# Gate differences taken by GpSimd instead of ScalarE's bias, with units of a pass reordered

### What does this kernel compute?

```python
qkv = x @ W_qkv.T; z = x @ W_z.T; b_raw = x @ W_b.T; a_raw = x @ W_a.T
qkvc = silu(causal_conv4(qkv))            # q, k: 16 heads of 128; v: 32 heads
q, k = l2norm(repeat(q, 2)), l2norm(repeat(k, 2))
beta = sigmoid(b_raw)
g = -exp(A_log) * softplus(a_raw + dt_bias); decay = exp(g)
def step(state, inp):                     # over the 512 tokens
    state = state * d_t
    delta = (v_t - k_t @ state) * b_t
    state = state + outer(k_t, delta)
    return state, q_t @ state
y = rms_norm(o * silu(z)) * norm_w
out = y @ W_out.T
x = x + out                               # then cross attention and the feed-forward part
```

### What was edited?

GpSimd subtracts each token's own running sum from the clamped sums (`since_last`), and ScalarE takes one exponential over the four heads of a chunk in place of four with a bias. The first product of queries and keys stands before the last but one transpose of values; the last transpose of values stands before the second key projection; the third key projection is cut into four slices at other places; ScalarE, VectorE and the bank table follow that order. The product of queries and keys gets semaphores of its own. At the start, the gate rows and the norm weights are loaded before the convolution taps, and the norm weights are waited for later. In the preparation some semaphores are merged.

```diff
-        ("z", 3, "av"), ("tv", 1, "v"), ("pv", 3, "av"), ("tv", 2, "v"), ("qn", 0, "v"), ("qk", 0, "v"), ("qk", 1, "v"),
-        ("pk", 0, "av"), ("pk", 1, "av"), ("tv", 3, "v"), ("tk", 0, "v"), ("tk", 1, "v"),
+        ("z", 3, "av"), ("tv", 1, "v"), ("pv", 3, "av"), ("qk", 0, "v"), ("tv", 2, "v"), ("qn", 0, "v"), ("qk", 1, "v"),
+        ("pk", 0, "av"), ("tv", 3, "v"), ("pk", 1, "av"), ("tk", 0, "v"), ("tk", 1, "v"),
...
@@ sync
                 sp.dma_start(columns(0, 2 * KG), from_columns(g, 0, 2 * KG)).then_inc(sem("wk_in"), 16)
+                if i == 0:
+                    rows_of_gates(0)
+                    sp.dma_start(nw[:, :], normw).then_inc(sem("norm_in"), 16)
...
                 sp.dma_start(cw[:, i % 2, :, :].rearrange("p a n -> p (a n)"), convw[g]).then_inc(sem("cw_in"), 16)
-                if i == 0:
-                    rows_of_gates(0)
...
-                if i == 0:
-                    sp.dma_start(nw[:, :], normw).then_inc(sem("norm_in"), 16)
@@ tensor
                 projection(it, 7, every)
+                products(it, par, "qk", 0)
                 to_tokens(it, par, "tv", 2)
                 lower_32(it)
                 sums(it)
-                products(it, par, "qk", 0)
                 products(it, par, "qk", 1)
                 merge_32(it)
                 if not last:
                     projection(nxt, 0, every)
                 level_64(it, 0)
+                to_tokens(it, par, "tv", 3)
                 if not last:
                     projection(nxt, 1, every)
                 level_64(it, 1)
-                to_tokens(it, par, "tv", 3)
                 if not last:
                     to_tokens(nxt, par2, "tk", 0)
+                    projection(nxt, 2, (0,))
                 level_64(it, 2)
+                if not last:
+                    projection(nxt, 2, (1,))
                 at(pe, "X64", it, 2, 1)
                 was_read(pe, "v", it, "tv", HG - 1)
                 solve(it, 0)
                 if not last:
                     to_tokens(nxt, par2, "tk", 1)
-                if not last:
-                    projection(nxt, 2, front)
+                    projection(nxt, 2, (2,))
                 at(pe, "X64", it, 2, 2)
                 state_update(it, par, 0)
-                if not last:
-                    projection(nxt, 2, back)
                 was_read(pe, "v", it, "qk", 1)
                 within(it, 0)
+                if not last:
+                    projection(nxt, 2, (3,))
@@ scalar
             def exponential(it, par, c):
-                at(act, "cur", it, 1, 1)
-                at(act, "bounded", it, 2, c // 2 + 1)
-                for h in range(HG):
-                    last = act.activation(E[:, c, h, :], E[:, c, h, :], ACT.Exp, scale=-1.0,
-                                          bias=cur[:, par, GBLK, c, h:h + 1])
-                last.then_inc(sem("decays"), 1)
+                at(act, "since_last", it, NC, c + 1)
+                act.activation(E[:, c, :, :], E[:, c, :, :], ACT.Exp, scale=-1.0).then_inc(sem("decays"), 1)
...
-            act.wait_ge(sem("norm"), 1)
             last_tap(0, 0, 0, True)
...
                     ins.then_inc(sem("Y32"), 1)
+                if not last:
+                    exponential(nxt, par2, 0)
                 tanh_of_sum(it, 7)
+                if not last:
+                    exponential(nxt, par2, 1)
...
                 ins.then_inc(sem("Xm"), 1)
                 if not last:
-                    for c in range(2):
-                        exponential(nxt, par2, c)
                     last_tap(nxt, par2, 0)
...
                 if not last:
-                    exponential(nxt, par2, 2)
                     tanh_of_sum(nxt, 0)
-                    exponential(nxt, par2, 3)
                     last_tap(nxt, par2, 1)
...
                 if not last:
+                    exponential(nxt, par2, 2)
                     tanh_of_sum(nxt, 1)
-                    squares_of_keys(nxt, par2, 0)
                 at(act, "X64_full", it, 2, 2)
                 act.activation(Xm[0:64, pair(1), :, 64:128], levels[0:64, pair(1), :, :], ACT.Copy)\
                     .then_inc(sem("X64"), 1)
+                if not last:
+                    exponential(nxt, par2, 3)
+                    squares_of_keys(nxt, par2, 0)
@@ vector
                 values(it, par, 1)
+                attention(it, "qk", 0)
+                if not last:
+                    bounded(nxt, par2, 0)
                 conv(it, par, 7)
                 values(it, par, 2)
                 silu(it, par, 7)
                 weight_scale(it)
                 query_guard(it, par)
                 rounded_weights(it)
-                attention(it, "qk", 0)
                 attention(it, "qk", 1)
                 if not last:
-                    for c2 in range(2):
-                        bounded(nxt, par2, c2)
+                    bounded(nxt, par2, 1)
                     conv(nxt, par2, 0)
                     silu(nxt, par2, 0)
+                values(it, par, 3)
+                if not last:
                     conv(nxt, par2, 1)
-                values(it, par, 3)
@@ gpsimd
+            def since_last(it, par, c):
+                at(pool, "bounded", it, 2, c // 2 + 1)
+                pool.tensor_tensor(E[:, c, :, :], E[:, c, :, :], per_head(cur[:, par, GBLK, c, :]), ALU.subtract)\
+                    .then_inc(sem("since_last"), 1)
...
                 if not last:
                     gates(nxt, par2)
+                    for c in range(NC):
+                        since_last(nxt, par2, c)
                     for c in range(NC):
                         scaled(nxt, par2, c)
```

More of the change, by code:

```diff
@@ L104, in prepare @@
         s_tr, s_xts, s_ab, s_raw, s_store = (sem("a_" + n) for n in ("tr", "xts", "ab", "raw", "store"))
-        s_u, s_abs, s_exp, s_ln, s_na, s_sp, s_ea, s_b1, s_gate, s_cum, s_ec = (
-            sem("a_" + n) for n in ("u", "abs", "exp", "ln", "na", "sp", "ea", "b1", "gate", "cum", "ec"))
+        s_u, s_abs, s_exp, s_sp, s_ea, s_gate, s_cum, s_ec = (
+            sem("a_" + n) for n in ("u", "abs", "exp", "sp", "ea", "gate", "cum", "ec"))
         credited = (s_tr, s_xts, s_raw, s_store, s_ab, s_xln)
@@ L173, in _ @@
             dve.wait_ge(s_ea, 1)
-            dve.tensor_scalar(nega[:, :], nega[:, :], -1.0, None, ALU.mult).then_inc(s_na, 1)
-            dve.wait_ge(s_ln, 1)
+            dve.tensor_scalar(nega[:, :], nega[:, :], -1.0, None, ALU.mult).then_inc(s_sp, 1)
+            dve.wait_ge(s_ea, 2)
             dve.scalar_tensor_tensor(flat(soft), flat(u), 0.0, flat(absu), ALU.max, ALU.add).then_inc(s_sp, 1)
-            dve.wait_ge(s_sp, 1)
-            dve.wait_ge(s_na, 1)
+            dve.wait_ge(s_sp, 2)
             for b in range(B):
@@ L185, in _ @@
             dve.wait_ge(s_exp, B)
-            dve.tensor_scalar(flat(eb), flat(eb), 1.0, None, ALU.add).then_inc(s_b1, 1)
-            dve.wait_ge(s_b1, 1)
+            dve.tensor_scalar(flat(eb), flat(eb), 1.0, None, ALU.add).then_inc(s_sp, 1)
+            dve.wait_ge(s_sp, 3)
             dve.reciprocal(gates(BETA), flat(eb)).then_inc(s_gate, 1)
@@ L258, in _ @@
             act.wait_ge(s_exp, B + 1)
-            act.activation(flat(absu), flat(soft), ACT.Ln, bias=1.0).then_inc(s_ln, 1)
+            act.activation(flat(absu), flat(soft), ACT.Ln, bias=1.0).then_inc(s_ea, 1)
             for b in range(B):
@@ L282 @@
 PLACE = {(k, n): u for u, (k, n, _) in enumerate(BODY)}
-GROUP = {"pk": "next", "tk": "next", "kk": "pair", "zf": "next"}
-UNITS = {g: [u for u in BODY if GROUP.get(u[0], "this") == g] for g in ("next", "pair", "this")}
+GROUP = {"pk": "next", "tk": "next", "kk": "pair", "zf": "next", "qk": "query"}
+UNITS = {g: [u for u in BODY if GROUP.get(u[0], "this") == g] for g in ("next", "pair", "this", "query")}
+CREDITED = ("this", "query")
 UNIT = {(k, n): i for units in UNITS.values() for i, (k, n, _) in enumerate(units)}
@@ L408, in fill @@
             which = group(BODY[prev][0])
-            turn = it - bodies + int(which != "this") - int(kind in NEXT)
+            turn = it - bodies + int(which not in CREDITED) - int(kind in NEXT)
             for r in BODY[prev][2]:
-                done = freed(r, *BODY[prev][:2]) + (freed_in_all(r, which) if which == "this" else 0)
+                done = freed(r, *BODY[prev][:2]) + (freed_in_all(r, which) if which in CREDITED else 0)
                 pe.wait_ge(sem(which + "_free_" + r), turn * freed_in_all(r, which) + done)
@@ L427, in was_read @@
             per = freed_in_all(reader, which)
-            eng.wait_ge(free(reader, kind), it * per + (freed(reader, kind, n) + (per if which == "this" else 0)))
+            eng.wait_ge(free(reader, kind), it * per + (freed(reader, kind, n) + (per if which in CREDITED else 0)))
         CREDIT = {"square": 1, "square_k": 1, "O_read": 1, "yn": 2, "wq_out": 1}
@@ L932, in _ @@
             tanh_of_z(0, 0)
+            act.wait_ge(sem("norm"), 1)
             def body(it, par, last):
```

(17 more changed lines are left out.)

### Where does the old version spend its time?

The page is one execution under the profiler, slowest core; times in us unless marked ns, Lnnn a source line. Parts: engine busy times, 40 slices in busy tenths (PEclk is TensorE's granted clock), DMA queues, the critical chain, the costliest instruction groups (busy, mean ns, idle before and its releaser), DMA issues. The chain is left out here.

```text
span 3656.4 us, 64619 instructions
## 1 busy us (share of the span) xinstructions
PE 3404.0 (93%) x20082; PEld 2110.8 (58%) x20112; DVE 2281.6 (62%) x4048; ACT 1820.4 (50%) x4856; POOL 1540.2 (42%) x2972
## 2 busy tenths in 40 slices
PE   5799999999999999999999999999999999688997
PEld 4365556566656666555555565555666655455554
DVE  2466565655666666565666556666666556378987
ACT  2345544555555555444544444544444455366664
POOL 0344444444444444444444444444444444112221
PEclk9899999999999999999999999999999999799998
DMA  3322112221211222222222222222222211230000
GB/s 115 130 64 62 47 59 63 64 56 66 79 55 58 63 64 64 64 75 87 63 64 63 64 63 64 75 87 63 64 63 64 62 47 35 68 102 9 9 11 15
DMA packets 120660, 227.88 MB, mean 62 GB/s; under 512 B 56512, under 2 KB 58688, under 8 KB 106176
## 3 DMA queue, kind: packets, MB, share of 16 engines
q1 hardware_dynamic: 120384, 224.15, 20.4%
HBM read 206.28 MB, written 17.84 MB: 61 GB/s over the span
## 5 line engine op out<-in xcount | busy, mean ns | idle before, releaser
L542 PE MATMUL A<-xt,wqkv_sb 128*128 128x512 f32 x2048 | 968.7, 615 | 12.6 <-DMA cw<-in_convw 9.9
L1051 DVE SCALAR_TENSOR_TENSOR cv<-A,cw,cv 128x511 f32<-128x511 f32 (+2 forms) x768 | 573.7, 747 | 391.3 <-ACT cv L822 373.2
L1303 POOL TENSOR_TENSOR E<-E,br 128x512 f32<-128x512 f32 x128 | 129.3, 1041 | 1243.0 <-DVE br L1081 1213.7
L542 PEld LDWEIGHTS A<-xt,wqkv_sb 128*128 128x128 f32 x2048 | 396.1, 199 | 429.1 <-issue 417.2
L587 PE MATMUL A<-wz_sb,xt 128*128 128x512 f32 x1024 | 468.9, 596 | 10.5 <-issue 10.2
L612 PE MATMUL A<-wout_sb,yT 128*128 128x512 f32 x1024 | 463.8, 595 | 11.1 <-ACT yT L893 11.1
L1323 POOL TENSOR_TENSOR Xs<-Xs,Xd 128x126 f32<-128x126 f32 (+22 forms) x992 | 391.6, 395 | 77.7
L1320 POOL TENSOR_TENSOR Xd<-As,Xs 128x126 f32<-128x126 f32 (+22 forms) x992 | 375.4, 378 | 76.7 <-DVE As L1117 6.3
L836 ACT ACTIVATE th<-cv 128x512 f32<-128x512 f32 x256 | 160.8, 628 | 387.8 <-DVE cv L1051 387.8
L587 PEld LDWEIGHTS A<-wz_sb,xt 128*128 128x128 f32 x1024 | 189.2, 191 | 218.2 <-issue 216.6
L612 PEld LDWEIGHTS A<-wout_sb,yT 128*128 128x128 f32 x1024 | 187.0, 190 | 204.0 <-issue 184.3
(11 more groups left out here) (187 smaller groups left out, 6309.3 us busy)
## 6 DMA issues: line engine op xcount, KB each, us to landing
wqkv_sb<-in_wqkv SPq DMA_DIRECT2D x64, 1024.0 KB, 7.2
since<-rows_scratch SPq DMA_DIRECT2D x128, 256.0 KB, 7.7
wz_sb<-in_wz SPq DMA_DIRECT2D x32, 1024.0 KB, 8.0
wout_sb<-in_wout SPq DMA_DIRECT2D x32, 1024.0 KB, 6.9
wn<-in_wffn SPq DMA_DIRECT2D x32, 320.0 KB, 3.3
a_x<-in_x SPq DMA_DIRECT2D x4, 1024.0 KB, 5.3
xT_scratch<-xts SPq DMA_DIRECT2D x4, 1024.0 KB, 3.9
xt<-xT_scratch SPq DMA_DIRECT2D x4, 1024.0 KB, 5.0
```

What stands on the lines that cost most here:

```text
L542: last = pe.matmul(slot(kind, m)[:, :], wqkv_sb[:, k, n * P:(n + 1) * P], xt[:, k, :], start=(k == 0), stop=(k == HC - 1))
L1051: ins = dve.scalar_tensor_tensor(o, slot(kind, m)[:, 0:T - j], cw[:, par, n, TAPS - 1 - j:TAPS - j], o, ALU.mult, ALU.add)
```

### How long did it take before?

| | before |
|---|---|
| median of 3 runs | 3656.02 us (3652.63 to 3665.39) |
| profiled execution | 3658.25 us, span 3656.4 us |
| granted TensorE clock, mean of the span | 0.949 |
| TensorE busy | 3404.0 us, 93% |
| VectorE busy | 2281.6 us, 62% |
| ScalarE busy | 1820.4 us, 50% |
| GpSimd busy | 1540.2 us, 42% |
| HBM traffic | 61 GB/s over the span |

### What did the forecast say?

TensorE was taken to bound the delta net's passes. Waits cut by 2.7 - 1.3 = 1.4 us a pass, 45 us over 32 passes, plus 4 us at the start: 3656 - 49 = 3607 us; predicted 3609, range 3580 to 3645.

### What happened to the run time?

Run time went down by 2.5%.

The kernel after takes 3568.76 us, the median of four runs (3564.41 to 3570.07), against 3657.66 us for four runs of the kernel before (3652.63 to 3665.39). The ratio is 0.9753, with a 95% interval of 0.9733 to 0.9773: 89 us or 2.5% faster. The profiled execution had a span of 3562.4 us, 94.0 us under the span before.

What follows compares the result with a forecast made beforehand.

Steps and rivals of the forecast that it cites:

- The waits: TensorE's waits for the 64-level copy, activated keys and scaled values, 2.7 us a pass, mostly go; 1.3 us comes back.
- the new wait before the first state update: One slice instead of two between transpose and first state update; a new TensorE wait of about 0.9 us a pass.
- perhaps 0.4 us elsewhere: Further TensorE wait given back each pass, at no named place, perhaps 0.4 us.
- no product is added or removed, so only these waits can change: TensorE's products in the delta net's passes stay the same, so only its waits, 2.7 us a pass, can shrink.
- GpSimd off the path: Four subtractions of about 1041 ns, 4.2 us a pass, fall where GpSimd idles before the scaling.
- ScalarE's freed time: Sixteen exponentials of 388 ns become four of about 0.63 us; 3.7 us a pass freed, copies and taps sooner.
- The slices: Single slices of the third key projection, about 0.9 us each, fill gaps around the last 64-level step and solve.
- The start: VectorE's 15.03 us wait for norm weights no longer holds back the first conversion; some 4 us gained.
- The way to slower: Early attention product, bound and longer exponential chain delay query guard and next projection 2.5 us a pass; about 3690 us, chance 0.05.

### Why was the prediction right in its direction and wrong in its size?

**Measured against forecast.** The forecast was 3609 us (3580 to 3645), from 1.4 us a pass of TensorE's waits and 4 us at the start; measured were 3568.76 us, 89 us below 3657.66 us in place of 49.

**The waits: right in sum, in part by luck.** It was said that TensorE's waits for ScalarE's copy, the keys and the values (2.7 us a pass) would mostly go and that about half of that would come back elsewhere, 1.4 us net. TensorE's waits fell from 3.19 to 1.81 us a pass, 1.38 us. What came back was not what was named: the new wait before the first state update is 0.52 us a pass (14.6 us in 28), not 0.9 us. A pause of up to 2.0 us in the 32-level merge, 0.68 us a pass (19.1 us in 28 passes, in 13 of them), had not been foreseen, and stands where "perhaps 0.4 us elsewhere" was put down.

**The step that failed: "no product is added or removed, so only these waits can change".** The products were the same and yet took 1.25 us a pass less, because TensorE's clock was granted more. Before, the clock fell to half (0.50, 1.2 GHz) twice in most passes: around the small products of the 32-level, and once more around the last 64-level step and the first solve. In one such pass the waits left TensorE computing for 1.22 of 3 us ahead of the solve, and the solve took 2.08 us, against 1.16 us at full clock. The change shortened the idle time just there, and the second fall vanished, 4.67 us of half clock a pass; the first one grew, from 4.21 to 6.60 us. Together half clock went from 8.87 to 6.60 us a pass. The gain in the passes is thus two parts of nearly equal size over 30 passes: 41 us of waits (30 x 1.38) and 38 us of shorter busy time (30 x 1.25). With 5 us at the start and 10 us behind the passes they make up the 94.0 us between the two profiled executions. The forecast's sum had no term for the clock.

**The main cause, shown.** The kernel is faster because the new order leaves TensorE less idle time before the first solve, which saves that time and, in nearly equal part, keeps its clock up there. That the clock is a cause by itself was shown with two otherwise useless slices of 128x512 added to TensorE in the kernel before, around the last 64-level step, where it had waited. The kernel took 3580.5 us: 78 us faster while it computed about 1.8 us a pass more and waited only 1.20 us less. Half clock was down to 1.71 us a pass. With only the last transpose of values moved ahead, the waits fell by 0.39 us a pass, and the kernel took 3633.6 us, 28 us less than before; in its profiled run, at 3641.4 us, the clock fell as long as before.

The two halves of the change do not add. With only the last transpose of values moved ahead and the third key projection cut into slices, the kernel took 3576.6 us, 82 us less. With the rest of the change and not these two moves, that is with the product of queries and keys, the bound and two exponentials early, the other two exponentials late, GpSimd's subtraction and the new start, it took 3570.2 us, 91 us less. The whole change gains 89 us, each kernel being measured against the kernel before beside it. In both halves, and with the gaps filled, no half clock is left at the solve. What the rest of the change adds to the two moves is 0.63 us a pass less of waits (2.44 to 1.81 us) and 2.73 us more of half clock at the 32-level (3.87 to 6.60 us), so that a pass takes 92.08 in place of 91.99 us. The length of the three waits and the half clock at the solve go together: with 2.6 us a pass of these waits (before) it was 4.67 us a pass, with 2.3 us (only the last transpose of values moved) 3.87 us, and with 2.1 us (only two exponentials of ScalarE moved behind its 64-level copies) 3.19 us. In the kernels with 1.4 us or less there was none.

That last move alone gave 79 us (3581.6 us), and most of its gain in clock lay at the 32-level, where half clock fell from 4.21 to 1.71 us a pass. So the way to the gain differs from kernel to kernel, and what sets the length of the fall at the 32-level stays open: in the kernel before it came while TensorE was busy for 3.00 of 3 us with small products.

The Trainium skill, "TensorE: Matmul & The Clock Gate", section "What's actually happening", says that the throttled state is the default and that activity releases it, and names two states, of 1.2 and 2.4 GHz. The trace agrees with the two levels: the record holds 0.50 and 1.00 alone. The same page, section "A second HAM failure mode: psum-queue depth-cycling", tells of a kernel whose clock swings because of frequent short idles between groups of products. This trace agrees in kind at the solve: in the kernel before no single wait of TensorE from 200 to 2800 us was over 1.4 us, and the clock fell all the same.

**GpSimd off the path: right. ScalarE's freed time: not a cause.** It was said that GpSimd's subtractions (1041 ns forecast, 1048 ns measured) are off the path, and that some 3.7 us of ScalarE freed a pass make its copies come sooner. Only 2.5 us were freed: before, 140 exponentials of 388 ns overlapped and took 43.6 us together, and 35 wider ones now take 21.7 us. With the exponentials put back on ScalarE as four activations with a bias, at their new places, the kernel took 3566.6 us, no more than the kernel after, and no wait for the copies came back. What counted on ScalarE was where an exponential stood (3581.6 us with two of them moved alone), not how long it took.

**The slices: a means that was not needed.** The forecast had single slices of the third key projection fill the gaps at the 64-level step. With the slices put back where they were, and the rest of the change kept, the kernel took 3569.8 us.

**The start: right in direction.** 4 us were said; the profiled execution is 5.0 us ahead when the first pass has run its gate products. VectorE's 15.03 us wait for the norm weights is gone, while TensorE's wait for the taps grew from 9.9 to 14.9 us, with more loads ahead of them. But the four other kernels with the same start were ahead by only 1.7 to 3.0 us, so part of the 5.0 us is not the start's.

**The tail: missed.** What follows the last pass's gate products is 10.0 us shorter in the profiled execution, which the sum did not have. TensorE's waits in it fell from 86 to 77 us, which is nearly all of it. Which move does this was not tested.

**The way to slower: did not come.** The fear was that the early product holds back the query guard and the next projection by 2.5 us a pass. TensorE's wait for the query guard exists, but is 3.4 us in 10 of 28 passes, 0.12 us a pass.

### What carries over to other kernels?

Where TensorE is over 90% busy, look for short waits close together and read the granted clock in windows of a few microseconds around them: a wait of a microsecond there can cost as much again in products that run at half clock behind it. Price a move by waits first, and then ask whether it empties or leaves such a place; where several moves empty the same place, each can win most of the time by itself, and they do not add. A cheap test is to put a useless product into the gap: if the kernel gets faster by more than the waits that went, the clock has a part in it.

### What did the runs show of the hardware that was not expected?

Added work made the kernel faster: two more 128x512 slices a pass raised the mean granted clock from 0.949 to 0.980 in the profiled runs and cut 78 us from the median.

Time at half clock was not worth a fixed share of its length. With only the last transpose of values and the key slices moved it fell by 5.00 us a pass and TensorE's busy time (pass less waits) by 1.97 us, from 91.52 to 89.55 us. With only two exponentials moved behind the 64-level copies it was 3.98 us for 1.55 us. In the kernel after it was 2.27 us for 1.25 us, where the fall at the solve went and the one at the 32-level grew.

The fall at the 32-level is there in every pass of the kernels with the first product of queries and keys early (6.6 to 7.3 us a pass), in 28 of 30 passes before, and in all 30 with only the values moved. With values and slices moved it was there in 22 passes, and with the gaps filled or only the exponentials late in 8 each. Why was not found. In the kernels with that product early TensorE also pauses up to 2.0 us within the 32-level merge, in 11 to 13 of 28 passes, and the profile names no releaser:

```profile
997.00:1001.00 4.00, 3.25 (x96) 3.01 (x95) 3.83 (x8) 2.29 (x5) 2.04 (x2) 0.89 0.95 375
1001.00:1005.00 4.00, 2.87 (x23) 1.67 (x24) 3.53 (x8) 3.05 (x8) 0.32 (x1) 0.50 0.02 8
```

These are windows of the kernel after, the pause lying between 1000.25 and 1002.13 us; the DMA engines were 0.95 busy just before it. The DMA record of the kernel after has a transfer of 16 KB on its queue q8, of the kind "instruction", that starts 0.4 to 2.3 us ahead of each pause, and each pause ends 2.2 to 2.5 us after that start. That fits a TensorE that waits for its own instructions, but no run tested it, nor whether the busy loads have a part in it. The kernel with only values and slices moved has less of both, 3.87 us of half clock a pass and 0.5 us of pauses in 28 passes, but keeps 32.8 us of wait for the keys. Whether a kernel can be low in all three was not tried.
